# A transformer block on eight cores: 64-query blocks, three score banks, a reordered start, and VectorE copies for three pairs

## The chip, the cores and the metric

The program runs on all eight NeuronCores of one Trainium2 chip, the same code on each, with no communication between them. A core has TensorE (PE, matrix multiplications; its weight loads are shown as PEld), VectorE (DVE), ScalarE (ACT), GpSimd (POOL) and SyncE (SP, which only issues DMAs here). Cores 0 to 3 sit on one die, 4 to 7 on the other. The metric is the time on the device in microseconds of the slowest core. TensorE's clock has two levels, 1.2 and 2.4 GHz; the profile gives the granted level as 0.50 and 1.00.

## What is computed

Four sequences of 512 tokens with 128 features go through pre-norm attention (16 heads of 8 features, causal) and then a feed-forward part with a mixture of 8 experts, two of them chosen per token. Cut to what matters:

```python
x = embeddings                                     # (4, 512, 128)
n = layernorm(x)
q, k, v = n @ Wq + bq, n @ Wk + bk, n @ Wv + bv    # 16 heads of 8
s = where(j > i, -1e9, q @ k.T / sqrt(8))          # query i sees keys 0..i
x = x + concat(softmax(s) @ v) @ Wo + bo
n = layernorm(x)
c = sigmoid(n @ W_enc + b_enc) @ W_s2c + b_s2c     # 64 features
gate = normalised top 2 of softmax(c @ Wr + br)    # 8 experts
e = sum over experts of gate * (relu(c @ W1 + b1) @ W2 + b2)
x = x + layernorm(sigmoid(e @ W_c2s + b_c2s) @ W_dec + b_dec) * ln_g + ln_b
```

## The kernel before

**Tiling.** Two cores share a sequence. Each computes keys and values of all 512 tokens and queries and results of 256 of them: two tiles of 128 queries, chosen so that the two cores have equal causal work. The tokens are ordered so that own and other tiles alternate. `max_units` and `score_units` split a pair of heads into three units each. The eight pairs are worked in turns.

**One pair.** First the plain scores, queries on partitions: three units of TensorE matmuls into a ring of three PSUM banks (`ps_a`), from which VectorE adds the mask and takes each row's maximum (line 967, `masked_scores`, `mx`). POOL splits the maximum into two bf16 parts ("split", lines 506 and 508). TensorE turns these ("negmax", two matmuls into `ps_m`), and an engine copies the result into four extra rows of the stacked queries `qs` (L567 by ScalarE, L973 by VectorE; before, only pair 7 goes to VectorE). Then the scores a second time, with keys on partitions and the maximum already subtracted by these rows: two units "X" (two key tiles by 256 queries of a head) and one "Y" (two heads, two key tiles by 128 queries), into the banks `ps_b`. ScalarE takes the exponential (L574, `px`, `py`), POOL clears the part above the diagonal (L497), and TensorE multiplies with the values ("pv", `vp`) into `ps_v[0]` for heads 0 to 7 and `ps_v[1]` for heads 8 to 15.

**Order.** There is no scheduler: `schedule()` returns one list of steps, and each engine walks the list and does its own part. `FIRST_PAIRS` is the hand-written order of the start, `ORDER` that of a turn: in turn t stand the maxima of pair t+2, the split of t+2, the negated maxima of t+1, the scores of t and the values of pair t-2. Even turns multiply with `px` (key tiles 0 and 1), odd turns with `py`. `PADS` and `FILLS` are idle matmuls of ones that only keep TensorE busy. A step waits on semaphores: `take` for a free bank, `full` for a filled one, `read` for a bank that was emptied.

**Start.** Tokens arrive in two halves. VectorE takes statistics, normalises (L894, `xn`), TensorE turns `xn` to `xT` and computes keys and queries, and ScalarE and VectorE split both into three bf16 parts (`k_parts`, `q_parts`; the last part of the keys is the second L945). The first six heads are stacked by matmuls ("ksel", "qsel", with the patterns `same` and `shift` that POOL builds) and copies to `ks` and `qs` (L384, L386), the other ten by DMAs. POOL meanwhile clears and writes `vp`, `mask`, `identb`, `shift`, `same`, `sel`, `gate` and `number`. `ffn_setup` (L955, L957) prepares two biases of the feed-forward part; it stands in turn 5. `ctx_out` copies a value bank to `cu`, `ctx_tok` turns and divides it to `ctok`, `ctxT` turns that to `cT`.

Of the kernel before, what the change touches and what calls it, by code (L numbers as in the profile page):

```python
# [5 lines left out]
ALU = mybir.AluOpType  # L6
# [6 lines left out]
P = 128  # L13
# [8 lines left out]
A_BANKS, B_BANKS, V_BANKS, M_BANKS = 3, 2, 2, 1  # L22
# [8 lines left out]
HC = HID // P  # L31
GH = 4
# [11 lines left out]
END_ROWS = MAX_ROWS + 2  # L44
# [32 lines left out]
def key_tiles(g):  # L77
# [5 lines left out]
FILLS = (2, 14, 8, 0, 10, 2, 5)  # L83
ACT_NEGMAX = 7
# [16 lines left out]


SETUP_AFTER = ("score", 5, 0)
# [5 lines left out]
def schedule():  # L109
# [4 lines left out]
    for turn in range(2, PAIRS + 2):  # L114
        for kind, part, ahead in ORDER:
# [3 lines left out]
            if kind == "pv":  # L119
# [22 lines left out]
def build(nc, a, out):  # L142
# [10 lines left out]
    with ExitStack() as ctx:  # L153
# [14 lines left out]
        ps_s = (ps_b[0], ps_b[1], ps_v[1], ps_v[0])  # L168
# [11 lines left out]
        number = sb("number", [P, TQ, E, 2])  # L180
        sel = sb("sel", [P, 2, M])
# [71 lines left out]
        rows_in = sem("rows_in")  # L253
        ffn_in = sem("ffn_in")
# [5 lines left out]
        sel_set = sem("sel_set")  # L260
# [132 lines left out]
        def _(sp):  # L393
# [19 lines left out]
            for copy in range(PARTS):  # L413
                stack(sp, ks, k_parts, 2, copy, stacked)
# [9 lines left out]
        def _(pool):  # L424
# [38 lines left out]
            def selectors():  # L463
# [12 lines left out]
                for e in range(E):  # L476
                    nc.gpsimd.memset(number[:, :, e, :], float(e)).then_inc(sel_set, 1)
# [652 lines left out]
```

## Time and profile before

| what | us |
|---|---|
| median of three runs | 71.76 (71.46 to 71.81) |
| the profiled execution | 71.71 |
| its span on the slowest core, core 7 | 70.0 |
| spans of the eight cores | 67.7 to 70.0 |
| busy on core 7: PE, ACT, DVE, POOL | 57.8, 40.2, 37.7, 26.0 |

The span runs from the first to the last instruction of a core; the execution's time has 1.7 us more. The busy shares are averages over a start, a loop and a tail with different limits, so the timeline by stretches is the view to read. In a timeline row the first number is the start, the second the duration; a row of several instructions (x8) gives the time from the first start to the last end. The brackets give the idle time before and what ended it.

### The profile page before, as it was taken

What the parts mean: (1) busy time and instruction counts of PE and PEld (TensorE: products, weight loads), DVE (VectorE), ACT (ScalarE), POOL (GpSimd) and SP (SyncE); (2) the same over time, 40 slices, a digit from 0 to 9 for tenths busy, and PEclk for the clock granted to TensorE, in tenths of its full rate; (3) what the DMA queues carried; (4) which work ended last, traced back from release to release, by engine and by line L of the source; (5) the groups of instructions that cost most, each with busy time, mean ns of one, the idle gap of its engine ahead of it and who ended that gap; (6) DMA issues with size and microseconds to landing.
All of it is one profiled execution on the core that took longest, in us unless ns stands there. A gap on an engine that the chain in (4) does not pass through costs nothing. (4 is left out here: it accounts for less than half of the span.)

```text
span 70.0 us, 1416 instructions; the slowest of 8 cores (67.7 to 70.0 us)
## 1 busy us (share of the span) xinstructions
PE 57.8 (83%) x471; PEld 34.6 (49%) x471; DVE 37.7 (54%) x141; ACT 40.2 (57%) x80; POOL 26.0 (37%) x90
## 2 busy tenths in 40 slices
PE   3983899979997686999999899969649979999600
PEld 2752679536563452435365435456437754464500
DVE  0089347859565498888675630330620098381460
ACT  2638258048558773698793997226994265603910
POOL 5999568991205243353855354300004000000000
PEclk9999757999999999999999999999999999999997
DMA  0795200455448810000000000000000000000002
GB/s 0 224 133 111 90 0 7 147 137 172 150 122 307 352 55 0 0 0 9 0 0 0 5 0 0 9 0 0 0 0 0 0 0 0 0 0 9 0 0 75
DMA packets 2707, 3.70 MB, mean 53 GB/s; under 512 B 492, under 2 KB 2276, under 8 KB 2548
## 3 DMA queue, kind: packets, MB, share of 16 engines
q1 hardware_dynamic: 1820, 2.94, 14.4%
q0 software_dynamic: 432, 0.37, 2.1%
q10 hardware_dynamic: 448, 0.30, 1.5%
q8 instruction: 4, 0.07, 0.3%
q14 instruction: 3, 0.02, 0.2%
HBM read 2.37 MB, written 0.13 MB: 36 GB/s over the span
## 5 line engine op out<-in xcount | busy, mean ns | idle before, releaser
L967 DVE CUSTOM_DVE_ANT_0 masked_scores<-ps_a,mask 128x512 bf16<-128x512 f32 (+1 forms) x32 | 16.8, 556 | 6.2 <-PE ps_a L627 5.9
L574 ACT ACTIVATE px<-ps_b 128x512 f32<-128x512 f32 x16 | 9.3, 596 | 4.7 <-PE ps_b L627 4.5
L627 PE MATMUL ps_v<-ones 128*128 128x256 bf16 x61 | 9.4, 309 | 1.1 <-DVE ones L903 1.1
L627 PE MATMUL ps_b<-qs,ks 102*128 102x256 bf16 (+1 forms) x64 | 9.1, 247 | 1.3 <-ACT qs L567 0.7
L627 PE MATMUL ps_a<-ks,qs 102*128 102x512 bf16 (+1 forms) x32 | 8.9, 329 | 0.4 <-DVE qs L386 0.4
L627 PEld LDWEIGHTS ps_v<-ones 128*128 128x128 bf16 x61 | 6.7, 111 | 2.6 <-DVE ones L903 1.1
L627 PEld LDWEIGHTS ps_b<-qs,ks 102*128 102x128 bf16 x64 | 4.8, 97 | 5.2 <-ACT qs L567 2.0
L529 ACT ACT_TABLE_LOAD x5 | 6.4, 1283 | 1.4 <-PEq L1103 1.3
L497 POOL TENSOR_SCALAR_AFFINE_SELECT px<-px 128x128 f32<-128x128 f32 x16 | 4.7, 292 | 6.5 <-ACT px L574 6.4
L312 POOL DMA_DIRECT2D qs<-q_parts x9 | 5.3, 597 | 0.2 <-issue 0.2
L574 ACT ACTIVATE py<-ps_b 128x512 f32<-128x512 f32 x8 | 4.8, 598 | 0.5 <-PE ps_b L627 0.3
L627 PE MATMUL ps_v<-px,vp 128*32 128x256 f32 x64 | 4.9, 390 | 0.0
L567 ACT CAST qs<-ps_m 4x512 bf16<-4x512 f32 x7 | 4.0, 578 | 1.2 <-PE ps_m L627 1.0
L506 POOL CAST mx_parts<-mx 128x4 bf16<-128x4 f32 x8 | 1.5, 189 | 8.5 <-DVE mx L967 8.5
L627 PEld LDWEIGHTS ps_a<-ks,qs 102*128 102x128 bf16 x32 | 2.7, 96 | 3.8 <-issue 3.1
L521 POOL TENSOR_TENSOR x_all<-x,rows 128x256 f32<-128x256 f32 x1 | 0.7, 722 | 8.0 <-ACT x L588 8.0
L497 POOL TENSOR_SCALAR_AFFINE_SELECT py<-py 128x256 f32<-128x256 f32 x8 | 3.3, 407 | 1.0 <-ACT py L574 1.0
L384 ACT CAST ks<-ps_b 96x512 bf16<-96x512 f32 x3 | 1.7, 582 | 3.0 <-PE ps_b L627 3.0
L630 PE MATMUL ps_a<-ident,xn 128*128 128x128 f32 x6 | 1.2, 287 | 2.7 <-DVE xn L894 2.7
L606 ACT ACTIVATE spikes<-ps_a,w_ffn 128x256 f32<-128x256 f32 x3 | 1.4, 474 | 3.4 <-PE ps_a L627 3.4
L627 PE MATMUL ps_v<-py,vp 128*32 128x128 f32 x64 | 3.2, 283 | 0.0
L627 PE MATMUL ps_a<-ones 128*128 128x256 bf16 x18 | 3.1, 274 | 0.0
(151 smaller groups left out, 104.2 us busy)
## 6 DMA issues: line engine op xcount, KB each, us to landing
w_ffn<-in_w_ffn SPq DMA_DIRECT2D x1, 1101.0 KB, 7.9
ks<-k_parts SPq DMA_DIRECT2D x7, 80.0 KB
qs<-q_parts POOLq DMA_DIRECT2D x9, 40.0 KB, 3.2
rows<-in_rows SPq DMA_DIRECT2D x1, 260.0 KB, 6.0
ks<-in_zeros SPq DMA_DIRECT2D x1, 240.0 KB
w_attn<-in_w_attn SPq DMA_DIRECT2D x1, 193.0 KB, 3.9
ks<-k_parts ACTq DMA_DIRECT2D x2, 80.0 KB
x_all<-in_x SPq DMA_DIRECT2D x1, 128.0 KB, 2.8
```

The source lines that it names most:

```text
L312: eng.dma_start(tile[first:first + GAP * (DK - 1) + 1:GAP, EARLY:, :], parts[0:LATE * DK, part, :]).then_inc(done, 16)
L384: o = copy(ks[0:ENDS, i, :], ps[0:ENDS, :])
L497: nc.gpsimd.affine_select(out=v, in_=v, compare_op=ALU.is_ge, fill=0.0, base=0, pattern=[[0, v.shape[1]], [1, P]], channel_multiplier=-1). ...
L506: nc.gpsimd.tensor_copy(mx_parts[:, pair, :, :, 0], v).then_inc(nm_split, 1)
L521: nc.gpsimd.tensor_tensor(x_own, x1[:, :, :], ln_b.unsqueeze(1).to_broadcast([P, TQ, D]), ALU.add).then_inc(x1_lnb, 1)
L529: nc.scalar.activation(unused[:, n:n + 1], eps[:, :], function)
L567: nc.scalar.copy(*max_rows(s[1], ps)).then_inc(freed(s), 1)
L574: nc.scalar.activation(dst, ps_b[m % B_BANKS][:, :], ACT.Exp, scale=QSCALE).then_inc(probs, 1)
L606: nc.scalar.activation(spikes[:, c, :], ps[:, 0:NQ], ACT.Tanh, bias=bias[:, c:c + 1], scale=0.5).then_inc(freed(s), 1)
L627: return nc.tensor.matmul(*args, start=start, stop=stop)
L630: return nc.tensor.transpose(dst, src, unit[0:src.shape[0], 0:src.shape[0]])
L967: o = nc.vector.tensor_tensor_reduce(out=masked_scores[:, h0 + n, c:c + w], in0=ps[:, w * n:w * n + w], in1=mask[:, c:c + w], scale=1.0, s ...
```

## The change

1. Blocks of 64. A core owns four blocks of 64 queries in place of two tiles of 128 (`OWN`), own and other blocks alternate, and the own tokens are loaded a second time as a tensor of their own, `x_own`. Of a score unit the columns that no query can see are left out: X has 256 + 192 columns in place of 2 x 256, Y 2 x (128 + 64) in place of 4 x 128, "pv" 256, 192, 128 and 64 in place of 256, 256, 128 and 128. The maxima keep their shapes.
2. Banks. Scores have three banks in place of two, values one in place of two: `ctx_out` of the first half must empty `ps_v[0]` before the values of pair 4 begin.
3. The start. 14 fills become 6, the pads of pair 1 become 2, 2, 2 in place of 2, 4, 4. `v_out` moves the copies of the values behind the first stacks, and the order of `FIRST_PAIRS` changes. POOL waits for all four `xn` before its masks and patterns; `sel` and `number` come from memory.
4. VectorE copies the negated maxima of pairs 3, 5 and 7, not of 7 alone.
5. `ffn_setup` goes behind the last `ctx_tok`, where the 8 fills of `FILLS[2]` fall away.

```diff
-A_BANKS, B_BANKS, V_BANKS, M_BANKS = 3, 2, 2, 1
+A_BANKS, B_BANKS, V_BANKS, M_BANKS = 3, 3, 1, 1
-FILLS = (2, 14, 8, 0, 10, 2, 5)
-ACT_NEGMAX = 7
+FILLS = (2, 6, 0, 0, 10, 2, 5)
+DVE_NEGMAX = (3, 5, 7)
...
-SETUP_AFTER = ("score", 5, 0)
...
-    steps += [("ctx_out", 1), ("ctx_tok", 1)]
+    steps += [("ctx_out", 1), ("ctx_tok", 1), ("ffn_setup",)]
...
-        x_own = x_all[:, 0:KT:2, :]
+        x_own = sb("x_own", [P, TQ, D])[:, :, :]
...
                 pool.wait_ge(mask_set, 2)
+                pool.wait_ge(xn_ready, KT)
...
-            selectors()
...
-                if kind == "negmax" and s[1] < ACT_NEGMAX:
+                if kind == "negmax" and s[1] not in DVE_NEGMAX:
...
+                    if what == "X":
+                        dst, src = px[:, h, 0:7 * BLOCK], ps[:, 0:7 * BLOCK]
+                    else:
+                        dst = py[:, h:h + 2, 0:3 * BLOCK]
+                        src = ps[:, :].rearrange("p (h t) -> p h t", h=2)[:, :, 0:3 * BLOCK]
...
-                    if g == 2 and i == 0:
-                        pe.wait_ge(s_freed[2], len(ring_s) // S_BANKS)
+                    if g == G // 2 and i == 0:
+                        pe.wait_ge(ctx_sb, 1)
```

The first place is GpSimd behind its clearing of `mask` and `identb`, up to the DMAs that stack the late heads' queries. Before:

```order
L436 AFFINE_SELECT identb<-identb 128x128 [waits mask_set]
L440 AFFINE_SELECT mask<-mask 128x128 x2
L445 MEMSET shift 128x600
L448 COPY same<-identb 128x192 [waits shift_set]
L450 COPY shift<-identb 128x6x24
L465 MEMSET sel 128x128
L466 MEMSET gate 128x256
L472 AFFINE_SELECT sel<-sel 32x64 [waits sel_set] x8
L477 MEMSET number 128x2x2 [waits sel_set]
L477 MEMSET number 128x2x2 x7
L312 DMA qs<-q_parts 8x10x256 [waits q_high]
```

Now:

```order
L437 AFFINE_SELECT identb<-identb 128x128 [waits xn_ready,mask_set]
L444 AFFINE_SELECT mask<-mask 64x64 [waits mask_set] x2
L447 MEMSET mask 64x128 [waits mask_set]
L444 AFFINE_SELECT mask<-mask 64x64 [waits mask_set] x2
L447 MEMSET mask 64x128 [waits mask_set]
L451 MEMSET shift 128x600
L454 COPY same<-identb 128x192 [waits shift_set]
L456 COPY shift<-identb 128x6x24
L309 DMA qs<-q_parts 8x10x256 [waits q_high]
```

The whole piece has moved behind the normalisation, and what stood between it and the DMAs is gone.

The second place is TensorE from the scores of pair 0 (`ps_b`) to the negated maxima of pair 1 (`ps_m`), with the maxima of pair 2 (`ps_a`). Before:

```order
L627 MATMUL ps_b<-qs,ks 128x256 [waits s_freed0,m_freed0]
L627 MATMUL ps_b<-qs,ks 128x256
L627 MATMUL ps_b<-qs,ks 128x256 [waits s_freed1]
L627 MATMUL ps_b<-qs,ks 128x256
L627 MATMUL ps_b<-qs,ks 128x128 [waits probs]
L627 MATMUL ps_b<-qs,ks 128x128 x3
L627 MATMUL ps_m<-identb,mx_parts 4x128 [waits nm_split,m_freed0]
L627 MATMUL ps_m<-identb,mx_parts 4x128
L627 MATMUL ps_a<-ones 128x256 [waits a_freed0]
L627 MATMUL ps_a<-ones 128x256
L627 MATMUL ps_a<-ks,qs 128x512 [waits s_freed1,s_freed0]
```

Now:

```order
L624 MATMUL ps_b<-qs,ks 128x256 [waits s_freed0,m_freed0]
L624 MATMUL ps_b<-qs,ks 128x192
L624 MATMUL ps_b<-qs,ks 128x256 [waits s_freed1]
L624 MATMUL ps_b<-qs,ks 128x192
L624 MATMUL ps_a<-ones 128x256 [waits a_freed0]
L624 MATMUL ps_a<-ones 128x256
L624 MATMUL ps_a<-ks,qs 128x512 [waits s_freed1,s_freed0]
L624 MATMUL ps_b<-qs,ks 128x128 [waits s_freed2]
L624 MATMUL ps_b<-qs,ks 128x64
```

The first maximum of pair 2 has moved ahead of the Y unit, and the Y unit no longer waits for an exponential (`probs`) but for a stack that left its bank (`s_freed2`).

The third place is TensorE from the last transposes of `cu` to the transposes of `ctok`. Before:

```order
L630 MATMUL ps_m<-ident,cu 128x128 [waits ctx_sb,m_freed0]
L630 MATMUL ps_m<-ident,cu 128x128
L627 MATMUL ps_v<-ones 128x256 [waits ctx_sb]
L627 MATMUL ps_v<-ones 128x256 x7
L630 MATMUL ps_a<-ident,ctok 128x128 [waits m_freed0,a_freed0]
```

Now:

```order
L627 MATMUL ps_m<-ident,cu 128x128 [waits ctx_sb,m_freed0]
L627 MATMUL ps_m<-ident,cu 128x128
L624 MATMUL ps_a<-ones,w_ffn 128x1 [waits ffn_in,a_freed0]
L624 MATMUL ps_a<-ones,w_ffn 128x1
L624 MATMUL ps_a<-w_ffn,ones 128x128 x2
L627 MATMUL ps_a<-ident,ctok 128x128 [waits m_freed0,a_freed0,ctx_sb]
```

The four matmuls of the setup stand where the fills stood; they and the transposes of `ctok` use the same bank, the first of `ps_a`, so the wait on `a_freed0` is now for VectorE's reading of the setup.

## Rows read from the trace of the kernel before

**Rows 1.** Spans and granted clock of two cores, from the view of the cores.
```profile
core 0: 68.8 us, clock 0.994
...
core 7: 70.0 us, clock 0.970
```

**Rows 2.** Stretches of core 7: busy time (count) of PE, PEld, DVE, ACT, POOL; clock; DMA.
```profile
7.24:13.20 5.96, 5.88 (x30) 4.76 (x30) 3.47 (x11) 2.80 (x7) 4.62 (x20) 0.71 0.16 48
13.20:20.82 7.62, 7.20 (x58) 4.04 (x57) 5.21 (x18) 4.28 (x9) 3.25 (x8) 1.00 0.49 143
20.82:27.61 6.79, 4.94 (x40) 2.75 (x37) 4.78 (x17) 4.63 (x8) 2.71 (x10) 1.00 0.51 189
27.61:39.60 11.99, 11.81 (x127) 5.89 (x128) 9.39 (x38) 8.80 (x16) 5.95 (x22) 1.00 0.01 2
...
47.43:67.71 20.28, 16.20 (x104) 10.49 (x103) 9.20 (x38) 11.62 (x26) 0.72 (x1) 1.00 0.00 1
```

**Rows 3.** Timeline of core 7, the normalisation and the end of the key parts.
```profile
5.03 0.99 DVE L894 TENSOR_SCALAR xn<-x_all,mv,rs 128x128 f32<-128x128 f32 x2
5.28 0.60 POOL L445 MEMSET shift<- 128x600 bf16 x1
...
6.13 1.11 DVE L894 TENSOR_SCALAR xn<-x_all,mv,rs 128x128 f32<-128x128 f32 x2
...
12.09 0.42 DVE L945 TENSOR_TENSOR k_parts<-k_rest,k_parts 128x256 bf16<-128x256 f32 x1
```

**Rows 4.** The same on core 5, the second pair of tiles and the key parts.
```profile
5.55 0.60 DVE L894 TENSOR_SCALAR xn<-x_all,mv,rs 128x128 f32<-128x128 f32 x2
...
9.99 0.45 DVE L945 TENSOR_TENSOR k_parts<-k_rest,k_parts 128x256 bf16<-128x256 f32 x1
```

**Rows 5.** The same on core 0.
```profile
5.25 0.77 DVE L894 TENSOR_SCALAR xn<-x_all,mv,rs 128x128 f32<-128x128 f32 x2
...
11.08 0.42 DVE L945 TENSOR_TENSOR k_parts<-k_rest,k_parts 128x256 bf16<-128x256 f32 x1
```

**Rows 6.** Stretch from 5 to 6 us, core 7 and then core 0 (columns as above).
```profile
5.00:6.00 1.00, 0.05 (x1) 0.00 (x0) 0.97 (x3) 0.98 (x2) 0.94 (x4) 1.00 0.57 78
...
5.00:6.00 1.00, 0.57 (x3) 0.09 (x1) 0.96 (x6) 0.78 (x2) 0.94 (x4) 1.00 0.88 100
```

**Rows 7.** Timeline of core 7, GpSimd's chained selects.
```profile
7.30 2.86 POOL L472 TENSOR_SCALAR_AFFINE_SELECT sel<-sel 32x64 f32<-32x64 f32 x8 [0.21 <-POOL gate L466]
```

**Rows 8.** Timeline of core 7, waits between 15 and 27 us.
```profile
15.02 0.38 PE L627 MATMUL ps_a<-ks,qs 102*128 102x512 bf16 x1 [0.42 <-DVE qs L386]
...
23.07 0.69 DVE L967 CUSTOM_DVE_ANT_0 masked_scores<-ps_a,mask 128x512 bf16<-128x512 f32 x1 [1.13 <-PE ps_a L627]
...
26.66 0.27 PE L627 MATMUL ps_m<-identb,mx_parts 128*4 128x128 bf16 x2 [0.72 <-POOL mx_parts L508]
```

**Rows 9.** Timeline of core 7 in the loop: value matmuls and copies of negated maxima.
```profile
27.93 0.64 PE L627 MATMUL ps_v<-px,vp 128*32 128x256 f32 x8
...
30.90 0.42 PE L627 MATMUL ps_v<-py,vp 128*32 128x128 f32 x8
...
32.53 0.58 ACT L567 CAST qs<-ps_m 4x512 bf16<-4x512 f32 x1
...
33.48 0.64 PE L627 MATMUL ps_v<-px,vp 128*32 128x256 f32 x8
...
41.13 0.70 DVE L973 CAST qs<-ps_m 4x512 bf16<-4x512 f32 x1 [1.48 <-PE ps_m L627]
```

**Rows 10.** Timeline of core 7: the setup, the first value copy, the transposes of `ctok`.
```profile
36.36 0.50 PE L627 MATMUL ps_a<-ones,w_ffn 128*128 128x1 f32 x4
...
37.59 0.28 DVE L957 SCALAR_TENSOR_TENSOR rows<-rows,ps_a 128x128 f32<-128x128 f32 x1
...
40.54 0.38 ACT L577 COPY cu<-ps_v 128x256 f32<-128x256 f32 x1
...
47.43 0.41 PE L630 MATMUL ps_a<-ident,ctok 128*128 128x128 f32 x2
```

More of the change, by code:

```diff
@@ L31 @@
 HC = HID // P
+BLOCK = P // 2
 GH = 4
@@ L414, in _ @@
                 stack(sp, ks, k_parts, 2, copy, stacked)
+            own = a["x"].rearrange("(t u two r) d -> u two r t d", u=2, two=2, r=BLOCK)
+            for u in range(2):
+                sp.dma_start(x_own[BLOCK * u:BLOCK * u + BLOCK, :, :], own[u, 0]).then_inc(x_own_in, 16)
             sp.dma_start(rows[:, :], a["rows"].partition_broadcast(P)).then_inc(rows_in, 16)
@@ L1092 @@
     rows = np.concatenate([f["bo"], f["b_dec"], f["ln_g"], f["ln_b"], f["br"]])
+    sel = np.zeros((P, 2, M), np.float32)
+    for e in range(E):
+        sel[STRIP * (e // 2) + e, e % 2] = 0.5
+    sel = sel.reshape(P, 2 * M)
     w_ffn = np.concatenate([
@@ L1105 @@
     for core in range(CORES):
-        order = TILE_ORDER[core % 2]
-        tiles = x[core // 2].reshape(KT, P, D)
+        own, other = OWN[core % 2], OWN[1 - core % 2]
+        blocks = x[core // 2].reshape(2 * KT, BLOCK, D)
         k_rows = np.zeros((END_ROWS, 2, S), np.float32)
@@ L1111 @@
             k_rows[M_PARTS * head:M_PARTS * head + M_PARTS, head] = -1.0
-        if order[1] > order[0]:
-            k_rows[MAX_ROWS, :, P:2 * P] = MASKED
-        if order[3] > order[2]:
-            k_rows[MAX_ROWS + 1, :, 3 * P:4 * P] = MASKED
-        maps.append({"x": np.concatenate([tiles[t] for t in order]), "w_attn": w_attn, "rows": rows, "w_ffn": w_ffn,
+        for i in range(KT):
+            if other[i] > own[i]:
+                k_rows[MAX_ROWS + i, :, P * i + BLOCK:P * i + P] = MASKED
+        maps.append({"x": np.concatenate([blocks[b] for pair in zip(own, other) for b in pair]), "w_attn": w_attn, "rows": rows, "w_ffn": w_ffn,
                      "zeros": np.zeros((1, LATE * S // 2), np.float32),
@@ L1125 @@
     for core in range(CORES):
-        for i in range(TQ):
-            t = TILE_ORDER[core % 2][2 * i]
-            y[core // 2, P * t:P * t + P] = results[core]["out"][P * i:P * i + P]
+        for i in range(KT):
+            b = OWN[core % 2][i]
+            y[core // 2, BLOCK * b:BLOCK * b + BLOCK] = results[core]["out"][BLOCK * i:BLOCK * i + BLOCK]
     return y
```

118 lines of the change are left out of this document (56 added, 62 removed).

## The prediction

> **What bounds the kernel now.** First the view of the cores: core 7 is the last, at a mean clock of 0.970, core 0 needs 68.8 us at 0.994 [rows 1]. Then the stretches of core 7: from 7.24 to 13.20 the clock is only 0.71 of full, later it is 1.00 in every row [rows 2]. So a part of the kernel's time is a start that goes wrong on some cores. The timeline says how. The normalisation of two tiles takes 0.99 us and then 1.11 on core 7, 0.60 on core 5; on core 7 the first one stands beside a memset of GpSimd and ends only after it (5.88, 6.02) [rows 3, 4]. Because TensorE waits for these tiles it is busy for 0.05 of the 1.00 us from 5 to 6 on core 7, on core 0 for 0.57 [rows 6]; core 7's clock then falls and core 0's does not. The last part of the keys is ready at 12.51 on core 7 (12.09 + 0.42), 11.50 on core 0 and 10.44 on core 5 [rows 3 to 5]. From there core 7 needs 57.5 us more (70.0 - 12.51), core 0 57.3: after this point the cores are alike, and I count from it. Call it K.
>
> Behind K, TensorE is busy for 7.20 of 7.62 us up to the first scores, for 4.94 of 6.79 up to those of pair 2, and for 11.81 of 11.99 in the turns of pairs 2 to 5 [rows 2]. The first stretch and the loop are TensorE's own length, the second is made of waits. A turn's length is the distance of its value matmuls: 2.97 for pair 2 (27.93 to 30.90), 2.58 for pair 3 (30.90 to 33.48) [rows 9].
>
> **The start up to K.** With GpSimd waiting for all four `xn`, nothing blocks VectorE. Core 7: 5.03 + 0.60, the gap of 0.11 that it has now (6.02 to 6.13), 0.60: 6.34 in place of 7.24, so -0.90. From the last `xn` to K core 5 needs 4.29 us (6.15 to 10.44) and core 7, at the low clock, 5.27. TensorE's idle time before its first transposes shrinks with the normalisation, to about what core 0 has now, so I take the full clock: 6.34 + 4.29 = 10.63. Core 0 gives 5.25 + 0.60 + 0.11 + 0.60 + 4.29 = 10.85 and becomes the last. **Term 1: 12.51 - 10.85 = 1.66 off.** The cover for GpSimd's delayed work is those 4.29 us, since TensorE's first stack needs its patterns. Chained selects start 0.36 apart (2.86 for eight) [rows 7]; five selects and two clears at that price and one memset and two copies at no more than the memset's 0.60 are 4.3 us. It just fits; what is over is paid in full, and I keep 0.3 for it in the range. GpSimd then issues its DMAs no later than now, because `sel` and `number` (2.86 us for the selects alone) are gone.
>
> The row shows a normalisation that ends after the memset, 0.99 for 0.60. The Trainium skill (SBUF — State Buffer, section "Who interferes with whom") says that GpSimd and VectorE share a pair of ports as a lock, in VectorE's two-port modes against any GpSimd instruction, and with two SBUF inputs against one that reads SBUF. By the second half the delayed copies of `same` and `shift` could hold up L945, which has two SBUF inputs. That speaks against the change, and it is a rival below.
>
> **Fills.** On core 7 the first stack's matmuls begin at 13.20, where [rows 2] cut the stretch, 0.69 behind K: the 14 fills stand before them. A fill has 256 columns, at 2.4 GHz 0.107 us, so eight fewer are 0.86. That is more than the 0.69, of which 0.1 stays as latency. **Term 2: 0.59 off.**
>
> **First stretch, to the scores of pair 0.** TensorE goes without: 0.42 of waiting for VectorE's first stack [rows 8], because two more stacks now stand before the first maximum, and four pads at 0.107, 0.43. The four copies of the values move behind the stacks of head 0 and are hidden, as VectorE then waits for the first maximum anyway. **Term 3: 0.85 off.** Below it: the split of pair 0 may wait for GpSimd's nine DMAs, and then up to 0.3 comes back.
>
> **Second stretch, to the scores of pair 2.** Its chain now is: exponentials of pair 0, negated maxima 1, scores 1, and meanwhile the maxima of pair 2, which VectorE starts late, after 1.13 of idling; TensorE then waits 0.72 for their split [rows 8]. With three score banks and the first maximum of pair 2 moved ahead of the Y unit, VectorE starts it about one unit earlier and the second no longer waits behind scores. The three exponentials and ScalarE's copy, which come before the scores of pair 1, stay. I take the 0.72 and 0.1 for the shorter exponentials. Bounds: nothing, if the copy is the limit throughout, and 1.85, all of TensorE's idle time there [rows 2]. **Term 4: 0.82 off.**
>
> **The loop.** A turn with `px` has two steps of value matmuls of 256 columns, one with `py` two of 128, and they differ by 0.39: 0.2 a step, 0.1 for 64 columns. The change takes 64 columns from one step of each turn, 0.1. Scores lose 64 columns per X unit and 128 per Y unit, 0.027 and 0.053 at 2.4 GHz. No row has a matmul of 64 columns, so the 0.053 has the ends 0 and 0.053; I take half. Together (0.1 + 0.054 + 0.027) 0.18 per turn. The `px` turn becomes 2.79, the `py` turn 2.40. In the `py` turn the copy by ScalarE is close: 32.53 + 0.58 = 33.11, and the next turn's scores start at once [rows 9]. It leaves 2.47. In `px` turns VectorE has the copy, 0.70, beside its maxima: 9.39 busy in four turns is 2.35 each [rows 2], so 3.05 against 2.79. I take 3.1 for pair 2, where VectorE is behind, and 2.75 for pair 4, whose surplus the `py` turn between absorbs. The setup has left turn 5: that turn is 11.99 less the other three, 11.99 - 2.97 - 2.58 - 2.97 = 3.47, now also 2.47. Sum 3.1 + 2.47 + 2.75 + 2.47 = 10.8. **Term 5: 1.2 off.** If VectorE bounds nothing, 1.5; if it bounds every turn with a copy (3.05 and its neighbours as before less the setup), 0.7.
>
> **The single value bank.** The values of pair 4 now wait for ScalarE's `cu`. It comes behind ScalarE's copy for pair 6 and the Y exponential; in the `py` turn of today ScalarE's copy ends at 33.11 [rows 9], the exponential may take half a microsecond (an estimate, below the 0.58 of the copy of as many columns), then 0.38 for `cu` [rows 10]: 34.0, against values that would start at 33.48. 0.6 on, less four steps of values that are 64 columns narrower, 0.1 each (0.4). **Term 6: 0.2 on.** Bounds 0 and 0.6.
>
> **The setup.** Its place in the tail is that of eight fills, 0.9 us, so its matmuls cost nothing by themselves. But the transposes of `ctok` now wait for VectorE to read the setup's bank. In the loop that took from 36.36 to 37.87 (37.59 + 0.28) [rows 10], 1.5 us. Begun where the fills began, 0.9 to 1.0 before 47.43, it ends 0.5 to 0.6 behind it. **Term 7: 0.55 on.** Lower bound 0 (if VectorE reads earlier than I think), upper bound 1.0.
>
> **Sum.** 1.66 + 0.59 + 0.85 + 0.82 + 1.2 - 0.2 - 0.55 = 4.37 off. 71.71 - 4.37 = 67.34; the median of the runs is 0.05 above the profiled execution. **67.3 us.**
>
> **Rivals.**
> A. *The low clock comes back* on one of the eight cores, since the metric takes the last one. It costs 5.27 - 4.29 = 1.0: 68.3. For it: TensorE still idles before its first transposes. Against it: only two of eight cores have it now (one is in [rows 1]), the two that idle longest. 0.2.
> B. *VectorE bounds the middle*: its maxima are untouched by the change, so terms 4 and 5 shrink to 0 and 0.7. 67.3 + 0.8 + 0.5 = 68.6. For it: VectorE's 2.35 + 0.70. Against: it idles 1.13 at the start of pair 2. 0.17.
> C. *The delayed copies block L945.* Each blocked one waits at most 0.60, and two stand on the path, of which one meets a copy: 67.3 + 0.5 = 67.8. Rows bear it out little, 0.45 for 0.42 beside GpSimd's work [rows 3, 4]. 0.08. This is the rule of the Trainium skill cited above.
> D. *More is gained*: the second stretch gives up most of its 1.85 of idle time and the setup hides: 67.3 - 0.8 - 0.5 = 66.0. 0.1.
> E. *Slower than before*: behind the loop eight fills are gone and TensorE idles 0.55 while VectorE reads the setup; if the clock falls there and stays at 1.2 GHz, matmuls take twice as long. From 47.43 TensorE is busy for 16.20 us [rows 2]; without fills and overlap perhaps 9 lie on the path, so the whole tail low costs 9: up to 76.3, and with two thirds of it, 6, it is 73.3. It decides from 4.4 us on, half of the tail. Against: the tail has waits of TensorE as long as that now, at 1.00. 0.05.
> F. *The change doesn't do what it says*: GpSimd is not what stretches the normalisation, and the start stays as it is: 67.3 + 1.66 = 69.0. Against: it is short exactly where the memset comes later. 0.04.
>
> **How the numbers follow.** The forecast, 66.7 to 67.9 by the bounds of its terms, has 0.36; the rivals as given. From 65.9 to 69.1 lie the forecast, A, B, C, D and F, 0.95; with errors of my sum that go past the ends I call it 0.8. What a measurement can tell from no change is 0.5%. Slower has E alone, 0.05; the same 0.01; faster 0.94.
>
> **What would show it.** Step by step in the profile of the changed kernel: `xn` at 0.60 for two tiles on every core and the last by 6.6; a clock of 1.00 between 7 and 13 us; the first stack 0.1 behind K; the first scores 6.8 behind K, the scores of pair 2 12.7 behind it; turns of 2.5 and 2.8; a wait of 0.6 before the values of pair 4 for `cu`; a wait before the transposes of `ctok` that ends with L957's successor. I am wrong if GpSimd's chain ends after K, if VectorE shows no idle time from pair 2 on, or if the clock falls behind the loop.

## The result, and the profile after

| | before | changed |
|---|---|---|
| median, us | 71.78 (71.46 to 73.44, 4 runs) | 67.66 (67.48 to 68.86, 4 runs) |
| profiled execution | 71.71 | 67.64 |
| its slowest span | 70.0 (core 7) | 65.8 (core 0) |

The ratio is 0.9432, with a 95% interval of 0.9385 to 0.9479. The forecast of 67.3 was 0.36 too low and its range held the time. In some executions the cores of one die run slower, by some per cent of the time; the medians contain these executions, the ratios leave them out.

The kernel before is also uneven by itself: of 25 more of its executions 17 have a core at a mean clock under 0.98, as core 7 in [rows 1]. Seven of the other eight take 70.6 to 71.1 us. Against these the change gains about 3.0 us and not 4.1. The rest is, as far as the profiled execution shows it, the low clock of the start, which came on no core of the changed kernel's.

First the cores of the changed kernel, against [rows 1]. The spans lie within 0.4 us of each other, where they were 2.3 apart, and core 7 is no longer the straggler.

```profile
core 0: 65.8 us, clock 0.998
...
core 3: 65.7 us, clock 1.000
core 4: 65.8 us, clock 0.984
...
core 7: 65.6 us, clock 0.984
```

Then the stretches of core 0, with the columns of [rows 2]. The stretches are cut where a step of TensorE begins: first stack (11.06), scores of pair 0 (17.96), of pair 2 (23.72), of pair 6 (34.76), end of the values (40.85), transposes of `ctok` (43.29).

```profile
5.00:6.00 1.00, 0.28 (x2) 0.25 (x3) 0.93 (x7) 0.80 (x2) 0.00 (x0) 1.00 0.83 87
7.24:13.20 5.96, 5.29 (x39) 3.42 (x37) 4.42 (x12) 3.76 (x10) 5.35 (x14) 1.00 0.29 86
11.06:17.96 6.90, 6.67 (x52) 3.72 (x53) 5.89 (x21) 4.24 (x9) 5.33 (x11) 1.00 0.57 164
17.96:23.72 5.76, 4.50 (x40) 2.77 (x37) 4.13 (x15) 4.09 (x8) 2.65 (x10) 1.00 0.95 165
23.72:34.76 11.04, 10.19 (x120) 4.97 (x120) 10.15 (x37) 7.00 (x14) 5.61 (x22) 1.00 0.16 56
34.76:40.85 6.09, 5.63 (x91) 2.57 (x84) 1.78 (x8) 3.61 (x8) 3.06 (x11) 1.00 0.01 3
40.85:43.29 2.44, 1.30 (x10) 1.17 (x11) 0.96 (x5) 0.37 (x1) 0.00 (x0) 1.00 0.00 0
```

The granted clock of the second row is 1.00 where [rows 2] had 0.71, and so it is on all eight cores between 7 and 13 us. By the first row TensorE was not busier for it: it is busy for 0.28 of the 1.00 us, where core 0 had 0.57 in [rows 6], and its clock stayed up all the same. The next three stretches are shorter by what the changed steps gave (the loop 11.04 for 11.99); the last is longer, as the setup now stands in it.

The start in the timeline of core 0, against [rows 3 to 5]:

```profile
5.23 0.60 DVE L890 TENSOR_SCALAR xn<-x_all,mv,rs 128x128 f32<-128x128 f32 x2
...
5.94 0.60 DVE L890 TENSOR_SCALAR xn<-x_all,mv,rs 128x128 f32<-128x128 f32 x2
...
9.02 0.59 POOL L451 MEMSET shift<- 128x600 bf16 x1
...
9.67 0.54 POOL L454 COPY same<-identb 128x192 bf16<-128x192 bf16 x1
...
9.93 0.56 DVE L945 TENSOR_TENSOR q_parts<-q_rest,q_parts 128x256 bf16<-128x256 f32 x1
10.16 0.71 POOL L456 COPY shift<-identb 128x144 bf16<-128x144 bf16 x1
10.42 0.59 DVE L941 TENSOR_TENSOR k_parts<-k_rest,k_parts 128x256 bf16<-128x256 f32 x1
...
11.06 0.61 PE L624 MATMUL ps_b<-k_parts,same 128*32 128x512 bf16 x6 [0.46 <-DVE k_parts L941]
```

Each pair of tiles is normalised in 0.60 on every core, the last one ends at 6.54, and K is 10.42 + 0.59 = 11.01 in place of 12.51. The memset stands clear of the normalisation, at 9.02. But GpSimd's two copies now run beside the last parts, and both sides are longer: the copies take 0.54 and 0.71 where the kernel before had 0.34 and 0.52, the subtractions 0.56 and 0.59 where they had 0.42. From the last `xn` to K it is 4.46 to 4.51 on the eight cores.

And two waits behind it, GpSimd's DMAs with the split of pair 0 (its row ahead of the first scores), and the values of pair 4 behind `cu`:

```profile
10.68 5.31 POOL L309 DMA_DIRECT2D qs<-q_parts  x9
...
15.98 0.20 POOL L497 CAST mx_parts<-mx 128x4 bf16<-128x4 f32 x1
...
17.96 0.55 PE L624 MATMUL ps_b<-qs,ks 104*128 104x256 bf16 x4
...
35.11 0.37 ACT L574 COPY cu<-ps_v 128x256 f32<-128x256 f32 x1
...
35.53 0.64 PE L624 MATMUL ps_v<-px,vp 128*32 128x256 f32 x8 [0.40 <-ACT cu L574]
```

GpSimd issues nine DMAs without a pause and starts the split the moment they are done (10.68 + 5.31 = 15.99), 1.98 ahead of the first scores. Before, it was idle for 1.6 us before that split. This chain has become the next limit, as the experiments show.

### The profile page after: what moved, and what is told of

The parts are those of the page before. It is cut to its first block and busy times, and to the rows that moved or that the text cites. A ratio compares the mean times of both kernels' runs of the same rounds, so it can differ in the third digit from the quotient of the medians.

```text
span 65.8 us, 1358 instructions; the slowest of 8 cores (65.4 to 65.8 us)
## 1 busy us (share of the span) xinstructions
PE 52.9 (80%) x451; PEld 31.4 (48%) x451; DVE 38.0 (58%) x143; ACT 37.2 (57%) x78; POOL 24.4 (37%) x77
## 5 line engine op out<-in xcount | busy, mean ns | idle before, releaser
L571 ACT ACTIVATE px<-ps_b 128x448 f32<-128x448 f32 x16 | 8.5, 544 | 5.4 <-PE ps_b L624 5.3
L624 PE MATMUL ps_a<-ks,qs 104*128 104x512 bf16 (+1 forms) x32 | 8.9, 330 | 0.0
L624 PE MATMUL ps_b<-qs,ks 104*128 104x256 bf16 (+1 forms) x64 | 8.1, 234 | 0.5 <-ACT qs L559 0.5
L624 PEld LDWEIGHTS ps_b<-qs,ks 104*128 104x128 bf16 x64 | 4.6, 97 | 3.7 <-ACT qs L559 1.2
L489 POOL TENSOR_SCALAR_AFFINE_SELECT px<-px 64x128 f32<-64x128 f32 x16 | 4.5, 287 | 2.8 <-ACT px L571 2.3
L624 PE MATMUL ps_v<-px,vp 128*32 128x256 f32 (+1 forms) x64 | 4.5, 363 | 0.4 <-ACT cu L574 0.4
L571 ACT ACTIVATE py<-ps_b 128x384 f32<-128x384 f32 x8 | 3.9, 491 | 1.3 <-PE ps_b L624 1.2
L624 PEld LDWEIGHTS ps_a<-ks,qs 104*128 104x128 bf16 x32 | 2.8, 97 | 2.9 <-issue 1.6
L624 PE MATMUL ps_m<-identb,mx_parts 128*4 128x128 bf16 x16 | 2.2, 218 | 1.9 <-POOL mx_parts L499 1.7
L489 POOL TENSOR_SCALAR_AFFINE_SELECT py<-py 64x256 f32<-64x256 f32 x8 | 3.3, 408 | 0.7 <-ACT py L571 0.5
```

The lines of the kernel that those rows point to most:

```text
L489: nc.gpsimd.affine_select(out=v, in_=v, compare_op=ALU.is_ge, fill=0.0, base=0, pattern=[[0, v.shape[1]], [1, BLOCK]], channel_multiplier= ...
L571: nc.scalar.activation(dst, src, ACT.Exp, scale=QSCALE).then_inc(probs, 1)
L624: return nc.tensor.matmul(*args, start=start, stop=stop)
```

## The experiments

Points are given from K, the end of the last key part, on core 0 unless said. In the changed kernel all eight cores agree within 0.04 us: first stack +0.05, scores of pair 0 +6.95, of pair 2 +12.71, of pair 6 +23.75, end of the values +29.84, transposes of `ctok` +32.28. The runs were made in three groups, each with runs of the kernel before (medians 71.64, 72.29, 71.69; single runs 70.6 to 75.6); the second group (14 fills, two banks, ScalarE's copies, full columns) ran on another chip. Ratios of different groups therefore compare badly, and points behind K in the traces compare well.

**The start: GpSimd's place.** Alone on the kernel before, the wait for `xn`:

```diff
                 pool.wait_ge(mask_set, 2)
+                pool.wait_ge(xn_ready, KT)
```

> The kernel before, with this one line of the change: GpSimd waits for the four normalised tiles before its masks and patterns (its selectors and numbers still follow them). My theory: normalisation at 0.60 for two tiles on all cores, no low clock before 13 us, the last key part at about 11.0 on the slowest core in place of 12.5, and the whole gain of that kept, 1.4 to 1.7 us: 70.1 to 70.4. Against it: GpSimd issues its DMAs 2 to 3 us later than before, and if the split of pair 0 or the late heads wait for them, part of it comes back (70.8 to 71.5).

Median 73.14 (71.8 to 75.21) against 71.64, without a ratio: slower where 70.1 to 70.4 was expected. Core 4 is read, whose clock is 1.00 throughout. Three rows of its timeline:

```profile
5.54 0.60 DVE L895 TENSOR_SCALAR xn<-x_all,mv,rs 128x128 f32<-128x128 f32 x2
...
12.57 5.30 POOL L312 DMA_DIRECT2D qs<-q_parts  x9 [0.21 <-issue]
17.92 0.19 POOL L507 CAST mx_parts<-mx 128x4 bf16<-128x4 f32 x1
```

The normalisation is cured (0.60, K at 10.37), and the DMAs, behind `sel` and `number`, begin at 12.57, where core 7 of the kernel before had 10.76. The split follows them, and the first scores stand at K + 9.74 in place of 8.31. So the wait alone gives back 1.4 of what the start won.

Three other cores of this execution show more. On cores 3 and 5 TensorE waited 1.60 and 1.65 us for that split, and the clock from 20 to 24 us was 0.52 and 0.53; on core 4 it waited 1.45 and the clock held. On core 6 the normalisation took 0.60 too, but TensorE waited 1.19 for the weights `w_attn`; the clock was 0.72 from 7 to 13 us and K came at 12.71. So an undisturbed normalisation alone does not keep the clock up.

The same with `selectors()` moved to the step `ctxT` is term 1 alone:

```diff
                 pool.wait_ge(mask_set, 2)
+                pool.wait_ge(xn_ready, KT)
...
             shifted_units()
-            selectors()
...
+                if kind == "ctxT":
+                    selectors()
```

> The kernel before, with GpSimd's wait for the four normalised tiles, and its selectors and numbers moved behind the attention part, so that its DMAs are not late. It is the undisturbed normalisation alone. My theory: term 1 of the prediction, 1.4 to 1.7 us off 71.7 where a core's clock fell before, 0.7 to 0.9 against the executions of the kernel before without that; so 69.9 to 70.2. From the last key part on the distances are those of the kernel before, 8.2 to 8.3 to the first scores. Rival: something else is late in its place (14 fills, GpSimd), and it stays above 70.6.

Measured 69.96 (69.88 to 70.46), ratio 0.9836 (0.9746 to 0.9927). That is 1.7 us off the group's median, 1.2 by the ratio, and 0.7 off the fastest executions of the kernel before (70.6 to 70.7), which have no low clock, as expected. All cores have `xn` at 0.60, and core 0 stands at K + 8.34 for the first scores and + 33.13 at the end of the values, as before. The last K of the eight is at 10.90, 1.61 ahead of the 12.51 before, which bears out term 1 by itself. So is the reason borne out that `sel` had to leave.

Then the wait taken out of the changed kernel:

```diff
                 pool.wait_ge(mask_set, 2)
-                pool.wait_ge(xn_ready, KT)
```

> The changed kernel, with GpSimd no longer waiting for the four normalised tiles before its masks and patterns; all else stays. My theory: GpSimd's memset and copies then stand beside the normalisation again and stretch it, two tiles take 1.0 to 1.1 us in place of 0.60 on the cores whose tokens come late, so the last key part comes 0.7 to 0.9 later than with the wait, and on a core where TensorE idles about 1 us before its first transposes the clock falls as before and costs 1.0 more. Time: 68.4 to 69.4, against 67.66 with the wait. The rival (GpSimd is not what stretches it): the normalisation stays at 0.60 and the time at 67.7 or a little less, since the patterns are ready earlier and the last key parts no longer take 0.59.

Missed: 67.17 (67.09 to 67.21), ratio 0.9502 (0.9469 to 0.9534), some 0.5 us faster than the changed kernel. Timeline of core 0:

```profile
4.78 0.60 DVE L889 TENSOR_SCALAR xn<-x_all,mv,rs 128x128 f32<-128x128 f32 x2
4.97 0.62 POOL L443 TENSOR_SCALAR_AFFINE_SELECT mask<-mask 64x64 bf16<-64x64 bf16 x2
...
5.49 0.60 DVE L889 TENSOR_SCALAR xn<-x_all,mv,rs 128x128 f32<-128x128 f32 x2
...
6.81 0.59 POOL L450 MEMSET shift<- 128x600 bf16 x1
...
8.89 5.30 POOL L309 DMA_DIRECT2D qs<-q_parts  x9 [0.62 <-ACT q_parts L542]
...
10.19 0.42 DVE L940 TENSOR_TENSOR k_parts<-k_rest,k_parts 128x256 bf16<-128x256 f32 x1
...
15.32 0.19 POOL L496 CAST mx_parts<-mx 128x4 bf16<-128x4 f32 x1 [1.13 <-DVE mx L962]
```

The four selects and two clears of the 64-query masks have by themselves pushed the memset from 5.28 to 6.81, behind the normalisation, and the selects beside it don't stretch it (4.97 beside 4.78, 0.60). So the wait protects nothing here. Without it the last parts take 0.42, and from the last `xn` to K six of eight cores need 4.14 to 4.16 in place of 4.47 (core 0, shown, and core 3 need 4.52 and 4.47: TensorE's six matmuls with `w_attn` take 1.86 there in place of 1.65). The DMAs begin at K - 1.72 in place of K - 0.33, GpSimd is idle for 1.13 before the split, and the first scores are at K + 6.67 or 6.68 on all cores. The wait costs 0.33 up to K and 0.28 behind it.

Do the memset and the copies stretch it, then? This kernel puts them ahead of the masks, without the wait, so that they stand at 4.78 to 6.2:

```diff
-                pool.wait_ge(xn_ready, KT)
...
             masks()
             shifted_units()
+            query_masks()
```

> The changed kernel without GpSimd's wait for the four normalised tiles, and with the patterns (memset of shift, copies to same and shift) ahead of the query masks, so that they stand beside the normalisation as in the kernel before. The run without the wait alone did not bring the memset back beside it, since the chained mask selects ended at 6.8 us, so this is the test of the mechanism. My theory: a memset or copy of GpSimd holds up the normalisation, two tiles take 0.8 to 1.1 us on cores whose tokens come late, the last key part comes 0.6 to 0.9 later than without (10.9 becomes 11.5 to 11.8), and the time is 67.8 to 68.1 in place of 67.17; if a core's clock falls, 68.8 to 69.1. Rival (the selects or something else stretched it): 0.60 for two tiles and 67.1 to 67.3.

Measured 67.42 (67.23 to 68.82), ratio 0.9438 (0.9337 to 0.9539). Three of the four executions took 67.23, 67.28 and 67.56, 0.1 to 0.4 behind the 67.17 of the kernel without the wait; the times alone would fit the rival. The trace decides. Timeline of core 3:

```profile
4.78 0.60 POOL L452 MEMSET shift<- 128x600 bf16 x1
5.37 1.00 DVE L893 TENSOR_SCALAR xn<-x_all,mv,rs 128x128 f32<-128x128 f32 x2
5.44 0.34 POOL L456 COPY same<-identb 128x192 bf16<-128x192 bf16 x1
5.72 0.52 POOL L458 COPY shift<-identb 128x144 bf16<-128x144 bf16 x1
6.05 0.62 POOL L445 TENSOR_SCALAR_AFFINE_SELECT mask<-mask 64x64 bf16<-64x64 bf16 x2
6.43 0.60 DVE L893 TENSOR_SCALAR xn<-x_all,mv,rs 128x128 f32<-128x128 f32 x2
```

Beside the copies 1.00, beside the selects 0.60, in one kernel and on one core. The size was missed because memset and copies are over by 6.24: on the late cores they meet only the first pair of tiles, for 0.78 on core 0, where K comes last (11.29). Where the tokens came early (cores 1 and 6) the second pair took 0.81 and 0.78. On core 6 the first pair, from 4.95, took 0.60 with the memset beside it from 4.78 to 5.38, so the memset does not always stretch it.

The clock stayed at 1.00 on all cores between 7 and 13 us, though TensorE on core 0 had been idle for 1.69 before its first transposes. On core 7 of the kernel before it was idle for 1.05, and its clock fell. So the length of that wait alone doesn't decide; what does, is open.

The same order with the wait kept asks whether the copies beside the last parts are the cost:

> The changed kernel, with GpSimd building the patterns same and shift before the query masks, so that its two copies run about 1.5 us earlier, away from the last key and query parts of VectorE. Theory of the copies: the two last subtractions of two SBUF operands go from 0.56 and 0.59 back to 0.42, the last key part comes 0.3 earlier, and the time is 67.3 to 67.4. Rival: the selects of the masks, which also read SBUF and now stand there, hold them up as much, and nothing changes (67.6 to 67.7).

Measured 67.49 (67.44 to 67.54), ratio 0.9549 (0.9517 to 0.9581). On core 0 the last parts take 0.42, 0.46 and 0.41, so the stretching is all but gone, and from the last `xn` to K it is 4.24 in place of 4.47. The first scores are at K + 7.01 in place of 6.95, as GpSimd's DMAs begin at K - 0.31, so 0.17 of the 0.23 is left there, and 0.10 at the end of the values.

**The fills.**

```diff
-FILLS = (2, 6, 0, 0, 10, 2, 5)
+FILLS = (2, 14, 0, 0, 10, 2, 5)
```

> The changed kernel with 14 fills in place of 6 between the value projection and the first stack. My theory: eight fills of 256 columns are 0.86 us; TensorE waited 0.46 for the last key part, so the first stack starts 0.4 later and the time is 68.0 to 68.1. Rival: the fills keep the clock up on some core, and the time falls or stays (67.3 to 67.7).

Measured 68.09 (67.65 to 68.61), ratio 0.9491 (0.9351 to 0.9631), too wide for this question. That the median fits the 68.0 to 68.1 of the theory is luck. In the trace the stack is later, K + 0.40 on core 0 and + 0.66 on core 2, but the scores of pair 0 only at + 7.01 and + 7.27 (+6.95 with six fills). The traces together give a rule of this kernel: first scores = the later of (first stack + 6.61) and (first GpSimd DMA + 7.28). Changed kernel: 17.67 and 10.68 + 7.28 = 17.96, measured 17.96. With 14 fills 11.06 + 6.61 = 17.67 and 10.33 + 7.28 = 17.61, measured 17.67. Without the wait for `xn` 17.27 and 16.17, measured 17.29. With the patterns first it is 0.04 off (K + 6.97, measured 7.01). So the eight fills are worth 0.06 on most cores and 0.3 on one, and would be worth 0.35 (0.40 - 0.05) if GpSimd were out of the way.

**The banks.** Two score banks and two value banks, the first value copy back in its old place, everything else as changed:

```diff
-A_BANKS, B_BANKS, V_BANKS, M_BANKS = 3, 3, 1, 1
+A_BANKS, B_BANKS, V_BANKS, M_BANKS = 3, 2, 2, 1
...
-        ps_s = (ps_b[0], ps_b[1], ps_b[2], ps_v[0])
+        ps_s = (ps_b[0], ps_b[1], ps_v[1], ps_v[0])
...
-                        pe.wait_ge(ctx_sb, 1)
+                        pe.wait_ge(s_freed[2], len(ring_s) // S_BANKS)
```

> The changed kernel with two banks for scores and two for values as before; the order of steps stays, with the first copy of the values again behind the first values of pair 4. My theory: the wait of 0.4 before the values of pair 4 goes; but the Y scores of pair 0 wait for the first exponential again, and everything behind them at the start by 0.2 to 0.5; in the loop two banks are enough, as TensorE did not wait for exponentials there before. Together 67.4 to 67.9, about no change. Rival (the third score bank is what shortens the way from the scores of pair 0 to those of pair 2): that stretch goes from 5.8 back towards 6.8 us, and the time to 68.4 or more.

Measured 68.02 (67.71 to 68.2), ratio 0.9459 (0.9361 to 0.9557). The two stretches that answer, scores of pair 0 to pair 2, and scores of pair 6 to the end of the values:

```profile
18.67:24.53 5.86, 4.62 (x39) 2.76 (x36) 4.12 (x15) 4.21 (x8) 2.65 (x10) 1.00 0.76 231
...
35.58:41.42 5.84, 5.62 (x89) 2.52 (x84) 1.77 (x8) 3.65 (x8) 3.05 (x11) 1.00 0.01 3
```

5.86 for 5.76, and 5.84 for 6.09: the third score bank gives 0.10, the single value bank costs 0.25, and the end of the values is at K + 29.71 against 29.84. The whole time is higher all the same, 67.71 to 68.2. In the profiled execution the tokens of core 0 came late (K at 11.71), and on core 1 the clock fell behind the loop (more on this under the rivals). The gain of the second stretch is not the bank's.

**VectorE's copies.** Pairs 3 and 5 back to ScalarE:

```diff
-DVE_NEGMAX = (3, 5, 7)
+DVE_NEGMAX = (7,)
```

> The changed kernel with the negated maxima of pairs 3 and 5 copied by ScalarE again, VectorE having pair 7 alone. If VectorE is the bound in the turn of pair 2, as I assumed for its 3.1 us, taking 0.6 to 0.7 from it shortens that turn from 3.2 to about 2.9 and the time falls by 0.2 to 0.3 (67.3 to 67.4), unless ScalarE's copy, 1.6 us behind the second scores of a turn, sets the next turn. Rival (ScalarE bounds): turns of pairs 2 and 4 grow to 3.0 or more each, and the time is 67.9 to 68.2.

Measured 67.46 (67.44 to 68.57), ratio 0.9394 (0.9305 to 0.9482). On core 3, where K and the GpSimd chain are as in the changed kernel, the turn of pair 2 is 3.24 (3.24 changed), of pair 3 2.47 (2.55), and the values end at K + 29.74. So the copy on VectorE is worth nothing, or costs 0.1, and it is not what makes the turn of pair 2 long. The order around it is. The changed kernel on core 0, from the negated maxima of pair 2 (22.78) over the scores of pair 2 (23.72) to the negated maxima of pair 3 (25.58):

```profile
22.78 0.27 PE L624 MATMUL ps_m<-identb,mx_parts 128*4 128x128 bf16 x2 [0.79 <-POOL mx_parts L499]
...
23.41 0.69 DVE L963 CUSTOM_DVE_ANT_0 masked_scores<-ps_a,mask 128x512 bf16<-128x512 f32 x1 [0.80 <-PE ps_a L624]
23.72 0.37 PE L624 MATMUL ps_b<-qs,ks 104*128 104x256 bf16 x2
...
24.96 0.19 POOL L497 CAST mx_parts<-mx 128x4 bf16<-128x4 f32 x1 [1.73 <-DVE mx L963]
...
25.58 0.27 PE L624 MATMUL ps_m<-identb,mx_parts 128*4 128x128 bf16 x2 [0.41 <-POOL mx_parts L499]
```

TensorE takes the negated maxima of pair 2 only when their split is done, after 0.79 of waiting, and the maxima matmuls of pair 3 queue behind. So VectorE idles 0.80, the split of pair 3 comes late (24.96), and TensorE waits again, 0.41. One step exchanged:

```diff
-("negmax", 2), ("max", 3, 1), ("max", 3, 2), ("split", 3)
+("max", 3, 1), ("negmax", 2), ("max", 3, 2), ("split", 3)
```

> The changed kernel with the negated maxima of pair 2 behind the second maximum of pair 3 again, as in the kernel before; nothing else. In the changed kernel TensorE stands 0.8 us at them, waiting for GpSimd's split, VectorE idles 0.8 because the maxima of pair 3 stand behind them, and the split of pair 3 is then late by 0.4 in the turn of pair 2 (3.24 us long). My theory: that turn falls to about 2.85, and the time by 0.3 to 0.4, to 67.3. Rival (VectorE's copy of pair 3 makes that turn long): it stays at 3.2 and the time at 67.6.

Measured 67.20 (67.18 to 67.67), ratio 0.9452 (0.9366 to 0.9537). The same rows of its timeline on core 0:

```profile
22.10 0.27 PE L624 MATMUL ps_m<-identb,mx_parts 128*4 128x128 bf16 x2 [0.58 <-POOL mx_parts L499]
...
22.75 0.42 DVE L963 CUSTOM_DVE_ANT_0 masked_scores<-ps_a,mask 128x256 bf16<-128x256 f32 x1 [0.21 <-PE ps_a L624]
...
23.04 0.37 PE L624 MATMUL ps_b<-qs,ks 104*128 104x256 bf16 x2
...
23.69 0.19 POOL L497 CAST mx_parts<-mx 128x4 bf16<-128x4 f32 x1 [1.13 <-DVE mx L963]
...
24.42 0.27 PE L624 MATMUL ps_m<-identb,mx_parts 128*4 128x128 bf16 x2
```

VectorE waits 0.21 in place of 0.80. From the scores of pair 2 to the negated maxima of pair 3 it takes 1.38 (23.04 to 24.42) in place of 1.86 (23.72 to 25.58). The turn is 2.78 in place of 3.24, the next 2.71 in place of 2.55, and the values end 0.31 earlier behind K.

**The blocks.** Full width for scores, exponentials and values:

```diff
-                        dst, src = px[:, h, 0:7 * BLOCK], ps[:, 0:7 * BLOCK]
+                        dst, src = px[:, h, :], ps[:, :]
...
-                        w = NQ - BLOCK * kt
+                        h, dst = GH * g + j, ps_v[0][VW * j:VW * j + VW, (0 if kt < 2 else P):NQ]
```

> The changed kernel with scores, exponentials and values over the full columns again (2 x 256, 4 x 128, values 256, 256, 128, 128), on the tokens in blocks of 64. It adds terms to the result that the causal mask excludes, so its output is not the reference's. It prices the narrower units alone: by my sum 0.18 us in each of four turns, 0.4 in the values after them and 0.1 to 0.2 at the start, so 68.7 to 69.0 if TensorE is the bound throughout; 67.7 to 68.1 if VectorE or waits have taken over.

Measured 69.19 (68.75 to 69.51), ratio 0.9619 (0.9492 to 0.9746), above both ranges. In the profiled execution that has a reason apart from the columns: the tokens of core 0 came late (K at 11.68 in place of 11.01). The stretch to pair 2, the loop and the drain:

```profile
18.63:24.66 6.03, 4.67 (x40) 2.90 (x37) 4.18 (x15) 4.52 (x8) 2.65 (x10) 1.00 0.72 228
24.66:36.18 11.52, 11.05 (x120) 4.96 (x120) 10.53 (x39) 7.64 (x14) 5.93 (x23) 1.00 0.04 13
36.18:42.74 6.56, 6.07 (x84) 2.64 (x84) 1.51 (x6) 4.15 (x8) 2.83 (x10) 1.00 0.01 2
```

0.27, 0.48 and 0.47 longer, 1.22 together. TensorE in the loop is busy for 11.05 in place of 10.19, 0.86 more, of which 0.48 shows: with narrow units it has 0.85 of idle time in the four turns, 0.41 of it the wait above.

**The setup.** Back among the turns, one turn later than before, with its eight fills:

```diff
-FILLS = (2, 6, 0, 0, 10, 2, 5)
+FILLS = (2, 6, 8, 0, 10, 2, 5)
...
-    steps += [("ctx_out", 1), ("ctx_tok", 1), ("ffn_setup",)]
+    steps += [("ctx_out", 1), ("ctx_tok", 1)]
...
+                if steps[-1] == ("score", 6, 0):
+                    steps.append(("ffn_setup",))
```

> The changed kernel, with the setup of the two biases between the scores of pair 6 and the values of pair 4, where TensorE waits about 0.5 us for the only value bank, and with the eight fills back in front of the transposes of ctok. My theory: the setup costs about 0.9 of TensorE there, of which 0.5 is hidden by the wait, so 0.4 to 0.5 is added in the loop, and the distance from the last value matmul to the transposes of ctok goes from 2.4 back to 1.8: 67.4 to 67.6, 0.1 to 0.2 less than the changed kernel. Rival: the wait for VectorE in the tail is hidden by something else, so that moving it gains nothing and the loop's price is paid: 68.0 to 68.2.

Measured 67.47 (67.4 to 67.53), ratio 0.9546 (0.9513 to 0.9578). The two stretches around the end of the values:

```profile
34.17:40.70 6.53, 6.48 (x98) 3.54 (x92) 2.13 (x10) 3.61 (x8) 3.05 (x11) 1.00 0.01 3
40.70:42.53 1.83, 1.25 (x12) 0.99 (x11) 0.61 (x3) 0.37 (x1) 0.00 (x0) 1.00 0.00 0
```

The tail piece is 1.83 for 2.44 (-0.61), the drain 6.53 for 6.09 (+0.44): 0.17 better. TensorE is busy for 6.48 in the drain in place of 5.63, so the setup costs it 0.85, and about half of that fills the wait for `cu`.

**All that was cheap.** No wait for `xn`, the setup in turn 6, the negated maxima of pair 2 one step later:

> The three edits that should each gain, together on the changed kernel: GpSimd without the wait for the normalised tiles (measured alone 67.17), the setup in the turn of pair 6 (0.17 in the traces), the negated maxima of pair 2 later (0.3 to 0.4 expected). Sum: 66.6 to 66.8. If the shorter turn of pair 2 is taken back by VectorE in later turns, 67.0.

Measured 66.73 (66.41 to 69.02, 6 runs), ratio 0.9344 (0.9276 to 0.9412), the fastest median of all, and within the sum that was expected. On core 0 the points are + 6.68, + 12.44, + 29.71, and the transposes of `ctok` at + 31.54, 0.74 ahead of the changed kernel's. The intervals of the two ratios overlap a little; the points behind K do not.

## Why the prediction was right, and where it was not

By its own steps, in us off before (minus: on):

| step | forecast | measured | |
|---|---|---|---|
| 1 start up to K | 1.66 | 1.50 | 12.51 to 11.01 |
| 2 + 3 fills and first stretch | 1.44 | 1.36 | +8.31 to +6.95 |
| 4 second stretch | 0.82 | 1.03 | 6.79 to 5.76 |
| 5 loop | 1.2 | 0.95 | 11.99 to 11.04 |
| 6 value bank, drain | -0.2 | -0.08 | 6.01 to 6.09 |
| 7 setup | -0.55 | -0.62 | 1.82 to 2.44 |
| sum | 4.37 | 4.14 | 47.43 to 43.29 |

The measured sum takes core 7 before and core 0 after; behind the transposes of `ctok` they need 22.57 and 22.51. The execution came down by 71.71 - 67.64 = 4.07, as it has 0.13 more outside the span now.

*Start.* The size is right, and that GpSimd's work beside it stretched the normalisation is shown alone by the kernel with the wait and without `sel` (69.96, 0.60 on all cores). About 1.0 of the 1.50 is the low clock of [rows 2], and for that the prediction's reason, that TensorE would idle no longer than core 0 did, fails: it idles longer (busy 0.28 of 1.00 for 0.57), and the clock held. That part of the term came out without its mechanism. The last `xn` ends at 6.54, forecast 6.56; from there it is 4.47 in place of 4.29. That is rival C, given 0.08: it happened, at 0.33 over the 4.14 without contention, less than its 0.5. The rule of the Trainium skill named there (SBUF — State Buffer, "Who interferes with whom") points to just these two operations, and the rows agree in direction: two-input subtractions 0.56 and 0.59 for 0.42. I had it that the rows bore this out little. But those rows showed the subtractions beside other work, not beside a copy. The other half of what the prediction takes from the Trainium skill, that in VectorE's two-port modes any GpSimd instruction holds it up, the rows don't bear out if the normalisation runs in such a mode: it took 0.60 beside the selects.

*What frees the normalisation.* The prediction credits GpSimd's wait. In the changed order that fails: the added selects and clears move the memset out of the way, and the wait only delays nine DMAs and brings the copies beside the last parts (67.17 without it). The prediction's argument against rival F, that the normalisation is short exactly where the memset comes later, misreads core 5. The memset begins there no later than the 5.28 of core 7, beside the second pair of [rows 4] at 5.55, which took 0.60:

```profile
5.29 0.69 POOL L445 MEMSET shift<- 128x600 bf16 x1
```

Here the memset is the longer one, 0.69 for 0.60. On core 5 the second tile of the first pair had begun before the memset (5.10), on core 7 after it (5.33); whether that decides is not shown.

I priced the wait against the kernel before, and not against the order that the same change makes.

*Fills and first stretch.* The sum is right, the split between them is not. Term 2's 0.59 is the step that failed. The stack does stand earlier, K + 0.05 for K + 0.69, but the first scores don't follow: the fills are worth 0.06 there, because GpSimd's DMAs and the split of pair 0 come next, with 0.29 of loss over the stack's own path. The prediction had that as "up to 0.3 comes back", as a bound and not in the sum, though the changed order put the DMAs at the end of a longer chain. By the kernel with 14 fills (K + 7.01) what term 3 names is worth 1.30 and not 0.85. The two errors nearly cancel, which is luck. The points were K + 6.8 forecast and K + 6.95 measured.

*Second stretch.* The time was 0.21 better than forecast, and its stated reason wrong in part: the third bank gives 0.10. With two banks 6.79 still becomes 5.86. Of that 0.93, 0.27 is the narrower units; the rest, 0.66, is a difference that I put down to the order and the pads of `FIRST_PAIRS`; they weren't tried apart, so this is not shown.

*Loop.* Turns forecast 3.1, 2.47, 2.75, 2.47; measured 3.24, 2.55, 2.77, 2.48. The 3.1 was right for a wrong reason. It isn't VectorE's copy (same turn without it), but TensorE waiting in order for the split of pair 2 with pair 3's maxima behind; exchanging two steps gives 0.46 of it back, and the next turn takes 0.16. Rival B, VectorE as the bound of the middle, did not come: it is busy for 10.15 of 11.04, which is close to its limit, but the loop is 0.95 shorter and taking two copies from VectorE gave 0.1.

*Value bank and setup.* The wait for `cu` is 0.40, forecast 0.6. The drain gains 0.47 from narrow units that the term credited at 0.4, and the single bank costs 0.25 by the two-bank run. These two alone would make the stretch 0.22 shorter, and it is 0.08 longer; no run prices the 0.30 between them. The setup's term is right within 0.07, and undoing it alone returned 0.61.

*Rivals.* A (low clock at the start) came on no core of the profiled execution. D and F did not come. E, the slower case, was a clock that falls behind the loop: it stays at 1.00 in the stretch of 2.44 although TensorE is idle for 1.14 of it, and the piece behind it is as long as before on all eight cores. But the danger was real and its price was not. In two kernels with the same tail one core did lose the clock there, core 1 with two banks and core 7 with full columns. Core 1, two banks:

```profile
44.00:46.00 2.00, 2.00 (x11) 1.63 (x11) 0.71 (x4) 1.40 (x3) 0.00 (x0) 0.50 0.00 0
```

The clock was back at 1.00 from 48 us, and the tail of these cores was 0.55 and 0.50 longer, far from the 4.4 that rival E needs.

The forecast's excess of 0.23 up to the transposes of `ctok` is 0.25 of the loop, 0.16 of the start, 0.08 of the first stretch and 0.07 of the setup, less 0.21 and 0.12 that went better.

## What to carry to other kernels

Price each edit against the order that the whole change makes. A removal is worth the distance to what is next late, so write both paths as sums to the same point (stack + 6.61, first DMA + 7.28) before crediting one. In a list that every engine walks in order, look at what stands behind a step that waits: one exchange of two steps gave 0.31 here, a third bank 0.10, and copies moved to another engine nothing. And before a wait is added to keep one engine away from another, look which of its operations really collide.

## What the runs showed of the hardware

Not every GpSimd instruction stretches VectorE's normalisation. Beside chained selects two tiles took 0.60 to 0.63 on all cores of the kernel without the wait, and at most 0.66 in the last kernel. Beside copies and the memsets behind them they took up to 1.17, and with a memset that began inside them up to 1.18. But they also took 0.60 beside a memset (core 5 before, core 6 with the patterns beside), so the rows leave open which overlaps collide. And contention goes both ways. GpSimd's copies, 0.34 and 0.52 alone, took 0.54 and 0.71 beside two-input subtractions, which themselves went from 0.42 to 0.56 and 0.59. Nine DMAs issued by GpSimd take 5.29 to 5.32, 0.59 each, in every kernel here, so their start sets their end. After a wait of 1 to 1.7 us TensorE's clock fell on some cores (core 7 before, cores 3 and 6 with the wait alone) and held on others (core 0 with the patterns beside), and the rows don't show what decides. A step of value matmuls of 64 columns does get shorter. Its eight take 0.32 from the first start to the last end, for 0.42 with 128 columns [rows 9], on core 0 of the changed kernel:

```profile
29.03 0.32 PE L624 MATMUL ps_v<-py,vp 128*32 128x64 f32 x8
```
